# Four graph layers on eight cores: new program orders on all engines and six idle matmuls

**Profiler page.** The page is one execution under the profiler, slowest core; times in us unless marked ns, Lnnn a source line. Parts: engine busy times, 40 slices in busy tenths (PEclk is TensorE's granted clock), DMA queues, the critical chain, the costliest instruction groups (busy, mean ns, idle before and its releaser), DMA issues.

```text
span 145.3 us, 2956 instructions; the slowest of 8 cores (136.3 to 145.3 us)
## 1 busy us (share of the span) xinstructions
PE 115.0 (79%) x996; PEld 79.4 (55%) x996; DVE 96.6 (67%) x325; ACT 87.1 (60%) x203; POOL 51.8 (36%) x79
## 2 busy tenths in 40 slices
...
DMA packets 3568, 6.94 MB, mean 48 GB/s; under 512 B 353, under 2 KB 1249, under 8 KB 3426
## 3 DMA queue, kind: packets, MB, share of 16 engines
...
q0 software_dynamic: 672, 1.57, 5.1%
...
## 4 chain that ended last, share of the span: by engine, by line
PE 49%; DVE 26%; ACT 8%; issue 7%; DMA 4%; POOL 3%; SPq 1%; DVEq 0%; POOLq 0%; ACTq 0%
PE banks L581 7%; DVE stats L88 5%; DVE rows L119 4%; DMA xt<-in_xt 4%; PE banks L546 3%; PE banks L683 3%; PE banks L945 3%; PE banks L974 3%; PE banks L934 3%; PE banks L417 3%; PE banks L1051 3%; POOL rstd L107 3%; DVE moments L92 2%; PE banks L696 2%; PE banks L596 2%
## 5 line engine op out<-in xcount | busy, mean ns | idle before, releaser
L557 DVE SCALAR_TENSOR_TENSOR pp<-banks,floor,adjt 128x1024 f32<-128x1024 f32 x16 | 20.2, 1268 | 6.9 <-PE banks L546 6.8
L581 PE MATMUL banks<-pp,yv 128*17 128x128 f32 x256 | 12.7, 336 | 2.2 <-ACT ot L588 2.2
L993 POOL TENSOR_TENSOR pp<-pp,adjtb 128x512 f32<-128x512 f32 x8 | 9.1, 1160 | 14.5 <-ACT pp L985 14.5
L128 ACT ACTIVATE rows<-rows,offset,rstd 128x128 f32<-128x128 f32 x24 | 10.5, 488 | 4.4 <-DVE offset L115 4.4
L985 ACT ACTIVATE pp<-banks,nobound 128x512 f32<-128x512 f32 x16 | 10.2, 684 | 3.6 <-PE banks L974 3.6
L534 ACT COPY rows<-banks 128x640 bf16<-128x640 bf16 x8 | 5.5, 692 | 11.3 <-PE banks L528 11.3
L119 DVE TENSOR_SCALAR rows<-rows,moments,rstd 128x128 f32<-128x128 f32 x24 | 11.0, 499 | 0.0
L88 DVE BATCH_NORM_STATS2 stats<-rows 128x6 f32<-128x128 f32 x48 | 10.3, 277 | 0.1
L581 PEld LDWEIGHTS banks<-pp,yv 128*17 128x17 f32 x256 | 6.9, 113 | 6.0 <-ACT ot L588 2.7
L993 DVE TENSOR_TENSOR pp<-pp,adjtb 128x512 f32<-128x512 f32 x8 | 6.6, 852 | 5.3 <-ACT pp L985 5.3
L974 PE MATMUL banks<-qt,kt 32*128 32x128 f32 x128 | 8.7, 283 | 1.1 <-DVE vv L845 1.1
...
## 6 DMA issues: line engine op xcount, KB each, us to landing
...
```

Source lines behind the costliest of these rows:

```text
L128: ins = self.nc.scalar.activation(self.rows[:, a, :], self.rows[:, a, :], ACT.Identity, bias=self.offset[:, a:a + 1], scale=self.rstd[:, a ...
L557: self.nc.vector.scalar_tensor_tensor(self.pp[:, g], self.S[g % 2][:, :].rearrange("p (h n) -> p h n", n=N), self.floor[:, n:n + 1], self. ...
L581: ins = self.nc.tensor.matmul(self.O[32 * h:32 * h + self.W, c:c + N], self.yv[:, n % 2, g * self.H + 4 * half + h, :], self.pp[:, g, 4 * ...
L993: ops.tensor_tensor(self.pp[n % 2][:, h], self.pp[n % 2][:, h], self.data.adjtb[:, tile(n), :].rearrange("p g n -> p (g n)"), ALU.mult).th ...
```

**Timings so far.**

| what | before |
| --- | --- |
| time, median of 3 runs | 151.51 us (150.33 to 151.57) |
| time of the profiled execution | 149.99 us |
| its span on the slowest core, 3 | 145.3 us |
| spans of cores 0 to 7 | 142.2, 139.3, 140.0, 145.3, 145.2, 141.6, 137.6, 136.3 us |
| mean granted clock of cores 0 to 7 | 0.873, 0.899, 0.896, 0.846, 0.845, 0.873, 0.906, 0.930 |
| busy on core 3: PE, DVE, ACT, POOL | 115.0, 96.6, 87.1, 51.8 us |
| bytes moved on core 3 | 6.94 MB |
| median time to landing: features by group, last stores | 5.7, 1.8 us |

**Reference program.**

```python
def reference(x, adj, nodemask, ...):     # x [128,128,128], adj [128,128,128]
    x = _layernorm(x + _L0_gnn_ref(x, adj, W, a))     # 8 heads: softmax over leaky(e1_i + e2_j) where adj, times Wh
    x = _layernorm(x + _L1_gnn_ref(x, adj, W, a))     # one head of the same kind, then elu
    x = _layernorm(x + _L2_gnn_ref(x, nodemask, adj, ...))  # gated sums by relation, then relu
    x = _layernorm(x + _L3_gnn_ref(x, adj, Wq, Wk, Wv, Wo, bo))  # 4 heads of scaled dot-product attention
    return x
```

**Patch.** The lists of the four compute engines are put in another order; the calls in them are the same, except that TensorE's list gains three calls of `awake`, of 3, 2 and 1 idle matmuls, which write bank 0 in place of bank 3. SyncE's list is unchanged. Among the moves: GpSimd's `load_adj` goes from behind `low` of group 1 to third place; `end.terms` and `end.combine` go from the middle of VectorE's list to its end; the order of `scores`, `tiles`, `attend` and `turn` is another throughout layer 0.

```diff
-WARM = (6, 2)
+WARM = (6, 2, 3, 2, 1)
...
-        self.W, self.S, self.W0, self.idled = pb[6], pb[6], pb[2], pb[3]
+        self.W, self.S, self.W0, self.idled = pb[6], pb[6], pb[2], (pb[3], pb[0])
...
         for _ in range(WARM[part]):
-            self.nc.tensor.matmul(self.idled[:, :], self.idle[:, 0:N], self.idle[:, :], start=True, stop=True)
+            self.nc.tensor.matmul(self.idled[part > 1][:, :], self.idle[:, 0:N], self.idle[:, :], start=True, stop=True)
...
         @block.gpsimd
         def _(pool):
-            const.set_idle(pool); l0.set_parts(pool, 0); l0.set_parts(pool, 1); l0.set_parts(pool, 2); l0.set_parts(pool, 3)
-            l0.values(pool, nc.gpsimd, 0); l0.high(pool, nc.gpsimd, 1); l0.low(pool, nc.gpsimd, 1)
-            data.load_adj(pool); data.load_adjtb(pool); l0.values(pool, nc.gpsimd, 1)
...
+            l0.set_parts(pool, 0); const.set_idle(pool); data.load_adj(pool); l0.set_parts(pool, 1); l0.values(pool, nc.gpsimd, 0)
+            l0.set_parts(pool, 2); l0.high(pool, nc.gpsimd, 1); l0.low(pool, nc.gpsimd, 1); l0.values(pool, nc.gpsimd, 1)
+            l0.high(pool, nc.gpsimd, 2); l0.low(pool, nc.gpsimd, 2); l0.set_parts(pool, 3); l0.values(pool, nc.gpsimd, 2)
+            l0.divide(pool, nc.gpsimd, 0); l0.residual(pool, nc.gpsimd, 0); l0.high(pool, nc.gpsimd, 3); data.load_adjtb(pool)
...
         @block.vector
         def _(dve):
...
-            r1.statistics(dve, 2); l1.denominators(dve, 3); l2.values(dve, 0); l1.divide(dve, 3); end.terms(dve)
...
-            l3.divide(dve, 3, 1, 2); end.combine(dve); l3.finish(dve, 3, 0, 1); r3.normalize(dve, 2, 0, 2)
-            r3.statistics(dve, 3, 0, 1); l3.finish(dve, 3, 1, 2); end.decide(dve); r3.statistics(dve, 3, 1, 2)
-            r3.normalize(dve, 3, 0, 1); r3.normalize(dve, 3, 1, 2)
...
+            l3.divide(dve, 3, 0, 1); l3.divide(dve, 3, 1, 2); r3.normalize(dve, 2, 0, 2); l3.finish(dve, 3, 0, 1)
+            l3.finish(dve, 3, 1, 2); r3.statistics(dve, 3, 0, 1); r3.statistics(dve, 3, 1, 2); r3.normalize(dve, 3, 0, 1)
+            r3.normalize(dve, 3, 1, 2); end.terms(dve); end.combine(dve); end.decide(dve)
...
             const.awake(pe, 0); const.product0(pe); const.awake(pe, 1); l0.hidden(pe, 0, 0); l0.hidden(pe, 0, 1)
-            l0.hidden(pe, 1, 0); l0.top_row(pe, 0); l0.hidden(pe, 1, 1); l0.top_column(pe, 0); l0.hidden(pe, 2, 0)
-            l0.hidden(pe, 2, 1); l0.tiles(pe, 0, 0); l0.top_row(pe, 1); l0.top_column(pe, 1); l0.scores(pe, 0, 0)
-            l0.scores(pe, 0, 1); l0.tiles(pe, 0, 1); l0.hidden(pe, 3, 0); l0.top_row(pe, 2); l0.hidden(pe, 3, 1)
-            l0.attend(pe, 0, 0); l0.scores(pe, 0, 2); l0.top_column(pe, 2)
...
+            l0.hidden(pe, 1, 0); l0.top_row(pe, 0); l0.top_column(pe, 0); const.awake(pe, 2); l0.hidden(pe, 1, 1)
+            l0.hidden(pe, 2, 0); l0.hidden(pe, 2, 1); l0.tiles(pe, 0, 0); const.awake(pe, 3); l0.top_row(pe, 1); const.awake(pe, 4)
+            l0.scores(pe, 0, 0); l0.top_column(pe, 1); l0.scores(pe, 0, 1); l0.tiles(pe, 0, 1); l0.top_row(pe, 2)
+            l0.hidden(pe, 3, 0); l0.scores(pe, 0, 2); l0.hidden(pe, 3, 1); l0.top_column(pe, 2); l0.scores(pe, 0, 3)
+            l0.tiles(pe, 1, 0); l0.attend(pe, 0, 0); l0.attend(pe, 0, 1); l0.top_row(pe, 3); l0.scores(pe, 1, 0); l0.tiles(pe, 1, 1)
```

More of the change, by code:

```diff
@@ L1204, in _ @@
[L1204 to L1208, removed]
@@ new lines, in _ @@
+            l0.high(pool, nc.gpsimd, 2); l0.low(pool, nc.gpsimd, 2); l0.set_parts(pool, 3); l0.values(pool, nc.gpsimd, 2)
+            l0.divide(pool, nc.gpsimd, 0); l0.residual(pool, nc.gpsimd, 0); l0.high(pool, nc.gpsimd, 3); data.load_adjtb(pool)
+            l0.low(pool, nc.gpsimd, 3); l0.divide(pool, nc.gpsimd, 1); l0.residual(pool, nc.gpsimd, 1)
+            l0.values(pool, nc.gpsimd, 3); l0.divide(pool, nc.gpsimd, 2); l0.residual(pool, nc.gpsimd, 2)
+            l0.residual(pool, nc.gpsimd, 3); l1.residual(pool, 0); r1.root_pool(pool, 0); l1.residual(pool, 1)
@@ new lines, in _ @@
+            r1.root_pool(pool, 1); l1.residual(pool, 2); r1.root_pool(pool, 2); l1.residual(pool, 3); r2.root_pool(pool, 0)
+            r1.root_pool(pool, 3); r2.root_pool(pool, 1); r2.root_pool(pool, 2); l3.mask(pool, nc.gpsimd, 0, 0); l3.biased(pool, 0)
+            l3.mask(pool, nc.gpsimd, 0, 1); l3.mask(pool, nc.gpsimd, 1, 0); r2.root_pool(pool, 3); l3.mask(pool, nc.gpsimd, 1, 1)
+            l3.mask(pool, nc.gpsimd, 2, 0); l3.biased(pool, 1); l3.biased(pool, 2); l3.mask(pool, nc.gpsimd, 2, 1)
@@ L1213, in _ @@
+            l3.biased(pool, 3); l3.mask(pool, nc.gpsimd, 3, 0); l3.mask(pool, nc.gpsimd, 3, 1)
         @block.scalar
@@ L1215, in _ @@
             nc.scalar.preload_act_table_set("natural_log_exp_and_others"); l0.copy_hidden(act, 0, 0); l0.copy_hidden(act, 0, 1)
[L1216 to L1243, removed]
@@ L1244, in _ @@
-            l3.exps(act, 3, 3); l3.reciprocals(act, 2); r3.normalize_act(act, 1); l3.copy_v(act, 3); l3.reciprocals(act, 3, 0, 1)
-            l3.reciprocals(act, 3, 1, 2); r3.root_act(act, 2); r3.normalize_act(act, 2); r3.root_act(act, 3, 0, 1)
-            r3.root_act(act, 3, 1, 2)
+            l0.copy_hidden(act, 1, 0); l0.copy_shift(act, 0); l0.factors(act, 0); l0.copy_hidden(act, 1, 1); l0.bases(act, 0)
+            l0.copy_hidden(act, 2, 0); l0.copy_hidden(act, 2, 1); l0.copy_rows(act, 0, 0); l0.copy_shift(act, 1); l0.factors(act, 1)
@@ new lines, in _ @@
+            l0.copy_rows(act, 0, 1); l0.copy_hidden(act, 3, 0); l2.check(act, 0); l0.bases(act, 1); l0.copy_shift(act, 2)
+            l0.copy_hidden(act, 3, 1); l0.factors(act, 2); l0.copy_rows(act, 1, 0); l0.copy_sums(act, 0, 0); l0.copy_rows(act, 1, 1)
+            l0.copy_turned(act, 0, 0); l0.copy_shift(act, 3); l0.copy_sums(act, 0, 1); l0.copy_rows(act, 2, 0); l0.bases(act, 2)
+            l0.copy_turned(act, 0, 1); l2.check(act, 1); l0.copy_sums(act, 1, 0); const.bounds(act); l0.copy_sums(act, 1, 1)
@@ new lines, in _ @@
+            l0.factors(act, 3); l0.copy_rows(act, 2, 1); r0.root_act(act, 0); l0.copy_turned(act, 1, 0); l2.check(act, 2)
+            l0.bases(act, 3); l0.copy_turned(act, 1, 1); l2.check(act, 3); l0.copy_rows(act, 3, 0); l0.copy_sums(act, 2, 0)
+            r0.normalize_act(act, 0); l0.copy_rows(act, 3, 1); const.lengths(act); l0.copy_turned(act, 2, 0); l1.copy_xt(act, 0)
+            l0.copy_sums(act, 2, 1); const.sizes(act); r0.root_act(act, 1); l0.copy_turned(act, 2, 1); l0.copy_sums(act, 3, 0)
@@ new lines, in _ @@
+            const.raised(act); l1.column_exp(act, 0); l1.row_exp(act, 0); l1.values_rest(act, 0); r0.normalize_act(act, 1)
+            l0.copy_sums(act, 3, 1); r0.root_act(act, 2); l1.copy_xt(act, 1); r0.normalize_act(act, 2); l1.divide_rest(act, 0)
+            l1.row_exp(act, 1); l1.elu_exp(act, 0); l1.column_exp(act, 1); l1.copy_xt(act, 2); l1.values_rest(act, 1)
+            r0.root_act(act, 3); nc.scalar.preload_act_table_set("exp_and_others"); r0.normalize_act(act, 3); l1.column_exp(act, 2)
@@ new lines, in _ @@
+            l1.row_exp(act, 2); l1.copy_xt(act, 3); l1.divide_rest(act, 1); l1.values_rest(act, 2); l1.row_exp(act, 3)
+            l1.elu_exp(act, 1); r1.normalize_act(act, 0); l1.column_exp(act, 3); l1.divide_rest(act, 2); l2.copy_xt(act, 0)
+            l1.values_rest(act, 3); l1.elu_exp(act, 2); l2.tanh(act, 0); r1.normalize_act(act, 1); l1.divide_rest(act, 3)
+            l2.copy_xt(act, 1); l1.elu_exp(act, 3); r1.normalize_act(act, 2); l2.tanh(act, 1); l2.copy_xt(act, 2)
+            r2.normalize_act(act, 0); l2.tanh(act, 2); r1.normalize_act(act, 3); l3.copy_xt(act, 0); l2.copy_xt(act, 3)
@@ new lines, in _ @@
+            l3.copy_k(act, 0); l3.copy_q(act, 0); r2.normalize_act(act, 1); l2.tanh(act, 3)
+            nc.scalar.preload_act_table_set("natural_log_exp_and_others"); l3.exps(act, 0, 0); l3.copy_xt(act, 1)
+            l3.exps(act, 0, 1); l3.exps(act, 0, 2); l3.exps(act, 0, 3); l3.copy_q(act, 1); l3.copy_k(act, 1); l3.copy_v(act, 0)
+            r2.normalize_act(act, 2); l3.exps(act, 1, 0); l3.exps(act, 1, 1); l3.copy_xt(act, 2); l3.reciprocals(act, 0)
+            l3.exps(act, 1, 2); l3.copy_v(act, 1); l3.exps(act, 1, 3); r2.normalize_act(act, 3); l3.copy_k(act, 2)
@@ new lines, in _ @@
+            l3.copy_q(act, 2); l3.copy_xt(act, 3); r3.root_act(act, 0); l3.reciprocals(act, 1); l3.exps(act, 2, 0)
+            l3.exps(act, 2, 1); l3.copy_k(act, 3); l3.exps(act, 2, 2); l3.exps(act, 2, 3); l3.copy_q(act, 3)
+            r3.normalize_act(act, 0); l3.copy_v(act, 2); l3.exps(act, 3, 0); l3.exps(act, 3, 1); l3.exps(act, 3, 2)
+            l3.exps(act, 3, 3); l3.reciprocals(act, 2); l3.copy_v(act, 3); r3.root_act(act, 1); l3.reciprocals(act, 3, 0, 1)
+            l3.reciprocals(act, 3, 1, 2); r3.root_act(act, 2); r3.normalize_act(act, 1); r3.normalize_act(act, 2)
@@ L1248, in _ @@
+            r3.root_act(act, 3, 0, 1); r3.root_act(act, 3, 1, 2)
         @block.vector
         def _(dve):
```

(69 more changed lines are left out.)

25 lines of the change are left out of this document (4 added, 21 removed).

**Forecast.** Arriving inputs, then TensorE's clock, were taken to bound the early kernel. The terms -6 + 1.5 + 1.5 = -3 us gave 148.5 us, range 144.5 to 154.

**Outcome.** Faster: a run takes 13.2% less time than it did.

The new kernel takes 131.24 us (median of 4 runs, 130.74 to 132.07) against 151.31 us of the kernel before in the same comparison: ratio 0.868, 95% interval 0.860 to 0.876. The forecast was 148.5 us, range 144.5 to 154. The profiled execution took 131.03 us; the spans of the eight cores are now 124.0 to 127.1 us, where they were 136.3 to 145.3. Some executions of any kernel here come out some per cent slower, so ratios compare only executions free of that (for the run e3 there were too few), while medians take them all.

What follows compares the result with a forecast made beforehand.

Steps and rivals of the forecast that it cites:

- the idle matmuls: Six on TensorE around the 12 to 21 us gap: hold the clock on every core, slowest ends near 139, about 6 us gained.
- an early load: GpSimd issues the 1 MB adjacency load early, sharing engines with node features: 3 us at 336 GB/s, charged 1.5 us.
- a longer end: Whole verdict follows VectorE's last normalization: about 2.5 us of steps, partly hidden by the last store, charged 1.5 us.
- its two charges: Costs set against the gain: 1.5 us for the early adjacency load, 1.5 us for the verdict at the end.
- the second group's product: TensorE call waiting for node features, still ahead of the first maximum; named beside the early load's 1.5 us charge.
- the last store: At the kernel's end, 1.8 us to landing: hides part of the verdict's about 2.5 us, leaving a 1.5 us charge.
- the steps lay off the path in the middle: Layers 1 and 2 lose the verdict's steps, which were off their path; no gain was counted.
- The bad case, 154 us: Early load idles TensorE before the tiles on some core, clock falls as now, both charges remain, nothing won: 154 us.

Runs made afterwards that it cites:

- e3: New kernel with loads, constants and layer 0 with its norm kept; layers 1 to 3 and verdict in old order, in the places left: 147.29 us.

**Why the prediction was wrong.**

The forecast was 148.5 us: 6 us won by the idle matmuls, 1.5 us lost by an early load and 1.5 by a longer end. The time came to 131.2. The direction was right; the terms were not, and one was missing.

**The missing term: the order itself.** The prediction gave the new order of four lists no term of its own, beyond its two charges. That is the step that failed, and the order is the main cause of the outcome. On the slowest core the 16 maskings of layer 0 on VectorE went from 40.4 to 28.2 us, the rest of layers 0 and 1 from 26.2 to 21.0, and layers 2 and 3 from 59.6 to 50.8: 26.2 us. Runs with mixed orders show that these belong to the order. With layer 0 in the new order, the six idle matmuls with it, and layers 1 to 3 in the old, the maskings still took 28.2 us on every core and the kernel 141.84 us. With layer 0 in the old order, without the six, and layers 1 to 3 in the new, layers 2 and 3 still took 50.8 us on every core and the kernel 147.23 us. Neither half gives the whole: the two gains of 9.2 and 3.8 us, by the medians, add up to less than the 20 us of both.

About 16 to 19 of the 26 us are waits gone at a nearly full clock. With the six idle matmuls added to the old order, the maskings took 34.6 to 37.7 us on the three cores with a mean clock of 0.91 or 0.92 there, against 28.2 (6.4 to 9.5 us). The rest of the old kernel, from the last masking to the end of layer 3, took 81.0 us on core 7 at a clock of 0.98, against 71.8 (9.2 us). In the maskings the rows name the waits: on the slowest core VectorE waited 6.8 us for scores and some 4 us for constants, and 1 us in the new order; on core 7, at a mean clock of 0.86, the wait for scores was 3.4 us. This could have been read beforehand: VectorE was busy for only 28.7 of the 40.4 us, and the new order has it busy for 27.3 of 28.2.

**The clock: the right effect from the wrong hand.** The prediction took the whole gain from six idle matmuls that hold the clock from 12 to 21 us, and priced it at 6 us. By the same comparisons some 8 to 11 of the 26 us went with the clock (3 to 6 in the maskings, 4.8 later). But it is the order that keeps it. With the six alone added to the old order the clock was 0.97 to 1.00 from 12 to 21 us on seven of the eight cores, as forecast; yet it fell later, and the kernel took 147.45 us, 1% less than the kernel before by the ratio (0.990). Without the six the new order took 132.68 us, and from 26 us on its clock was 1.00 on every core through layer 3. In the new kernel the six did not hold the clock from 12 to 21 us; it was 0.67 there on the slowest core. It is back at 1.00 by 18 us and stays there through layer 3; TensorE's longest wait in that stretch is 1.5 us, where it was 2.8.

**The early adjacency load: right mechanism, size missed.** The 1 MB load on GpSimd's queue was charged 1.5 us, half of its own 3 us at 336 GB/s. With that load issued later, and one check on ScalarE that needs it, the kernel took 125.99 us, so it cost 5.2. The prediction had named the call that would wait, the second group's product on TensorE, but priced only the load's share of the transfers. That call waited 3.43 us, where it had waited 0.20, and the clock fell to 0.50 behind it until about 18 us; the first masking came at 16.2 to 19.3 us and not 12.4 to 14.1. On the slowest cores the features landed 9.6 us after issue, and 5.7 before. The Trainium skill, "DMA: Bandwidth & Descriptors", section "Queues, rings and completion order", says that each DMA engine takes turns, packet by packet, between the queues that have work for it. The trace agrees as far as it goes: the load on GpSimd's queue, issued at 1.59 us, slowed features on SyncE's queue that were issued at 1.18 to 3.06 us. The turns themselves no row shows.

**The verdict at the end: right, undersized.** The end, from the last residual on, was charged 1.5 us and went from 5.2 to 7.8, by 2.6. The length of the flag's steps was estimated well (2.5 us); what failed is that the last store would hide 1 us of them. That the steps lay off the path in the middle nearly holds: put back there, the terms cost 0.6 us and saved 1.6 at the end.

**The bad case, 154 us.** It said that the early load would make TensorE idle and the clock fall as before, so that nothing would be won. Its first half came true: TensorE idled 3.43 us for features, and the clock fell. Its second half did not: in the new order the clock was back at 1.00 by 18 us, where in the old order it had stayed at 0.50 up to 32 us on the slowest core.

What stays open is which calls make the 5.8 us between 56.6 and 50.8 in layers 2 and 3 at full clock. GpSimd's list alone does not (131.01 us with its old order in layers 1 to 3), and the terms of the verdict, moved from there to the end, make 0.6. ScalarE's waits for scores of layer 3 fell from 3.3 us on core 7 before, at full clock, to 0.2, which the traces show and no run tests; no run puts the list of ScalarE, VectorE or TensorE alone back into the old order. Nor does any run leave the six idle matmuls out of the kernel with the later load.
